# Finishing of layer 2 in groups of seven tiles, deeper token gathers for the experts, and one stage for node rows and walk tables

## The diff under test

`node_pass` and `edge_pass` become `first_pass`: layer norm goes in parts of ten tiles ahead of the rows, and pieces of the table work are done by VectorE and TensorE after given tiles. In `finish_layer2` groups of seven tiles pass from the loads (three buffers) through ScalarE (self loop), GpSimd (add), VectorE (sum, statistics), ScalarE (normalization), TensorE; x and y are stored group by group, and logits are kept once in a group. In `expert_pass` there are six buffers of tokens instead of four, an expert's weights are loaded when those before are in, and the totals are added before the next tokens are copied.

```diff
-def node_pass(nc, k, d):
+def first_pass(nc, k, d):
...
+        XP = 10
+        XPARTS = [(c, min(c + XP, NT)) for c in range(0, NT, XP)]
+        TABLES = [(j, n) for j in range(SJ) for n in range(3)]
+        T_ENDS, T_WALK, T_WINDOWS, T_PLACE, T_TURN = 1, 4, 8, 12, 22
...
+                def store_tables(i):
+                    if i == 2:
+                        sp.wait_ge(windows_ready, 1)
+                        sp.dma_start(d["windows"].rearrange("(j p) -> j p", p=P), windows[:, :]).then_inc(tables_out, 16)
+                    if i == 4:
+                        sp.wait_ge(places_ready, 1)
+                        sp.dma_start(d["places"].rearrange("(j p) e -> p j e", p=P), place_b[:, :, :]).then_inc(tables_out, 16)
...
+                    if t % XP == 0 and t // XP + 1 < len(XPARTS):
+                        root(t // XP + 1)
...
+                def prepare_norm(t):
+                    if t == 0:
+                        measure(1, range(*XPARTS[1]))
+                    c = t // XP + 2
+                    if c < len(XPARTS) and t % XP >= XP // 2:
+                        lo, hi = XPARTS[c]
+                        first = lo + 2 * (t % XP - XP // 2)
+                        measure(c, range(first, min(first + 2, hi)))
+                    c = t // XP + 1
+                    if c < len(XPARTS) and t % XP == 0:
+                        variances(c)
+                    if c < len(XPARTS) and t % XP == 2:
+                        inverse_roots(c)
+
+                def norm(t):
...
+                def edge_step(n):
+                    if n == 0:
+                        dve.wait_ge(edges_in, 16 * SJ)
+                        nc.vector.tensor_tensor(place[:, :, :], edges[:, :, 1:E + 1], spread(lift[:, :], 2, E), ALU.subtract)
+                    if n == 1:
+                        nc.vector.tensor_tensor(same[:, :, :], edges[:, :, 0:E + 1], edges[:, :, 1:E + 2], ALU.is_equal)
...
+                def edge_work(t):
+                    if t == T_ENDS:
+                        find_ends()
+                    if t == T_WALK:
+                        plan_walk()
+                    if t == T_WINDOWS:
+                        keep_windows()
+                    if T_PLACE <= t < T_PLACE + 8:
+                        edge_step(t - T_PLACE)
+                    if T_TURN <= t < T_TURN + len(TABLES):
+                        copy_table(t - T_TURN)
+                list_firsts()
+                measure(0, range(*XPARTS[0]))
+                variances(0)
+                find_rows()
+                attention_weights()
+                inverse_roots(0)
+                for t in range(U):
+                    norm(t)
+                for t in range(NT):
+                    dve.wait_ge(multiplied, t + 1)
+                    nc.vector.tensor_copy(k["attn1"][:, t, :], pA[:, t % 2, 0:2 * HEADS1]).then_inc(a_copied, 1)
+                    if t + U < NT:
+                        norm(t + U)
+                    prepare_norm(t)
+                    edge_work(t)
...
+                def edge_work(t):
+                    if t == T_ENDS + 2:
+                        pe.wait_ge(ends_ready, 1)
+                        nc.tensor.matmul(ends, k["ones"][:, :], diag[:, :], start=True, stop=True).then_inc(ends_out, 1)
+                    if t == T_WALK + 3:
+                        pe.wait_ge(walk_ready, 1)
+                        nc.tensor.transpose(turned_w, at_window[:, :], k["ident"][:, :]).then_inc(windows_turned, 1)
+                    if T_TURN <= t < T_TURN + len(TABLES):
+                        q = t - T_TURN
+                        j, n = TABLES[q]
+                        if q == 0:
+                            pe.wait_ge(tables_ready, 1)
+                            pe.wait_ge(windows_ready, 1)
+                        if q >= 2:
+                            pe.wait_ge(table_copied, q - 1)
+                        for u in range(TPS):
+                            last = nc.tensor.transpose(tables[q % 2][:, u * P:(u + 1) * P], (place, last_one, src)[n][:, j, u * P:(u + 1) * P],
+                                                       k["ident"][:, :])
+                        last.then_inc(table_turned, 1)
...
-        y = m.sb("y", [P, NT, D])
-        basein = m.sb("basein", [P, U, D])
-        rows = m.sb("rows", [P, U, ROW2])
+        base = m.sb("base", [P, 3, U, D])
+        rows = m.sb("rows", [P, 3, U, ROW2])
+        y = m.sb("y", [P, 2, U, D])
...
+                load_rows(0)
+                load_rows(1)
+                for g in range(TRIPS):
+                    store_x1(g)
+                    if g >= 1:
+                        store_y(g - 1)
+                    if g + 2 < TRIPS:
+                        load_rows(g + 2)
+                store_y(TRIPS - 1)
...
+                for t in range(NT):
+                    g, j = t // U, t % U
+                    pool.wait_ge(self_weighed, t + 1)
+                    nc.gpsimd.tensor_tensor(base[:, g % 3, j, :], rows[:, g % 3, j, 0:D], base[:, g % 3, j, :], ALU.add).then_inc(self_added, 1)
...
+                def weigh(t):
+                    g, j = t // U, t % U
+                    act.wait_ge(base_in[g % 3], 32 * (g // 3 + 1))
+                    row = rows[:, g % 3, j, 0:D]
+                    nc.scalar.activation(row, row, ACT.Copy, scale=k["self_share"][:, t, 0:1]).then_inc(self_weighed, 1)
+
+                for t in range(2 * U):
+                    weigh(t)
+                root(0)
+                for g in range(TRIPS):
+                    norm(g * U)
+                    norm(g * U + 1)
                     for j in range(U):
-                        act.wait_ge(y_ready, i * U + j + 1)
-                        nc.scalar.copy(y[:, i * U + j, :], ycur[:, j % 2, :]).then_inc(y_kept, 1)
-                        after(act, y_turned, i * U + j + 1)
-                        after(act, gated, i * U + max(j - 1, 0))
-                        nc.scalar.copy(yT[:, j % 2, :, :].rearrange("p k n -> p (k n)"), pT[:, j % 2, 0:D]).then_inc(yT_ready, 1)
+                        copy_turned(g * U + j)
+                        if j + 2 < U:
+                            norm(g * U + j + 2)
+                        if g + 2 < TRIPS:
+                            weigh((g + 2) * U + j)
+                        if j == 2 and g + 1 < TRIPS:
+                            root(g + 1)
...
+                residual(0)
+                scales(0)
+                for g in range(1, TRIPS):
+                    residual(g)
+                    if g >= 2:
+                        keep_logits(g - 2)
+                    scales(g)
+                keep_logits(TRIPS - 2)
+                keep_logits(TRIPS - 1)
...
-    SX = 4
+    SX = 6
...
+                    if e == 1:
+                        sp.wait_ge(x_turned, 2)
+                    if e >= 2:
+                        sp.wait_ge(weights_in[e - 1], 32)
+                        sp.sem_inc(experts_in, 1)
                     sp.dma_start(w1[:, e, :, :], d["fw1"][e].rearrange("(k p) h -> p k h", p=P)).then_inc(weights_in[e], 16)
                     sp.dma_start(w2[:, e, :, :], d["fw2"][e].rearrange("(c p) o -> p c o", p=P)).then_inc(weights_in[e], 16)
                     if e == 0:
                         sp.dma_start(b2[:, :, :], d["fb2"].partition_broadcast(P)).then_inc(bias_in, 16)
-                for e in range(NEXP):
-                    sp.wait_ge(weights_in[e], 32)
-                    sp.sem_inc(experts_in, 1)
+                        sp.wait_ge(weights_in[e], 32)
+                        sp.sem_inc(experts_in, 1)
+                sp.wait_ge(weights_in[NEXP - 1], 32)
+                sp.sem_inc(experts_in, 1)
...
+                    if t >= 1:
+                        add_total(t - 1, expert[t - 1])
                     if t + 2 < TT:
                         copy_tokens(t + 2)
-                    if t >= 1:
-                        add_total(t - 1, expert[t - 1])
```

More of the change, by code:

```diff
@@ L146, in _ @@
             nc.gpsimd.tensor_copy(k["count"][:, :], count_i[:, :])
-def node_pass(nc, k, d):
+def first_pass(nc, k, d):
     with ExitStack() as ctx:
-        m = Memory(nc, ctx, "node")
+        m = Memory(nc, ctx, "first")
         x = m.sb("x", [P, NT, D])
@@ L180, in node_pass @@
[L180 to L300, removed]
-                for t in range(NT):
-                    b = t % 2
-                    if t + 1 < NT:
-                        if t >= 1:
-                            pe.wait_ge(turned_out, t)
-                        turn(t + 1)
-                    pe.wait_ge(turned_out, t + 1)
-                    if t >= 2:
-                        pe.wait_ge(h_copied, t - 1)
-                        pe.wait_ge(a_copied, t - 1)
-                    for kk in range(DK):
-                        nc.tensor.matmul(pH[:, b, :], xT[:, t % U, kk, :], w1[:, kk, :], start=(kk == 0), stop=(kk == 1))
-                    for kk in range(DK):
```

(208 more changed lines are left out.)

309 lines of the change are left out of this document (150 added, 159 removed).

## The program it belongs to

```python
xn = layernorm(x)
h1 = prelu(gat(xn, edges + self loops, heads=4, out=128, concat=True))
z = gat(h1, edges + self loops, heads=1, out=256)        # softmax over each node's edges
x = x + z + linear_attention(xn)
y = layernorm(x)
top_w, top_i = top_k(y @ Wg + bg, 2)                     # 8 experts
w = softmax(top_w)
out = x + sum over the 2 experts e of w_e * (gelu(y @ W1[e] + b1[e]) @ W2[e] + b2[e])
```

## The kernel as it stood

| | |
|---|---|
| time, median of 3 | 6074.43 us |
| profiled execution; its span | 6074.89 us; 6073.2 us |
| mean granted clock of TensorE (1 is full) | 0.846 |
| TensorE / VectorE / ScalarE / GpSimd busy | 73% / 54% / 46% / 58% |
| node rows; walk tables | 0 to 161 us; 161 to 230 us |
| walks and finishing of layer 1 | 230 to 4780 us |
| finishing of layer 2, to its token lists | 4780 to 5043 us |
| experts | 5043 to 6073 us |
| idle of TensorE before the up-projections, released by SyncE (L1856) | 33.7 us |

### Profiler output for the unedited kernel

One profiled execution on the slowest core, in us unless ns is written; L12 is line 12 of the kernel. 1 busy time (PEld: TensorE's weight loads), 2 busy tenths in 40 slices (PEclk: granted clock), 3 DMA queues, 4 the chain that ended last, 5 costly groups with the idle time before them and its releaser, 6 DMA issues. The chain is left out here.

```text
span 6073.2 us, 86394 instructions
## 1 busy us (share of the span) xinstructions
PE 4404.4 (73%) x20831; PEld 3240.0 (53%) x20831; DVE 3263.1 (54%) x8933; ACT 2788.6 (46%) x8556; POOL 3514.6 (58%) x3659
## 2 busy tenths in 40 slices
PE   7288888888888888646666666666655256988997
PEld 4266666666666667534444444444444144656665
DVE  3377767777777777745454555554544463222222
ACT  2276666767666777334444444433333121222222
POOL 0377777777777775047777777777777201333332
PEclk9699988999989999768787877777777658999999
DMA  4688888888888886345555555556665333111111
GB/s 161 175 244 237 238 238 242 243 240 245 240 238 243 244 242 188 105 127 141 142 141 141 142 142 141 139 148 167 167 167 158 108 98 137 44 44 43 44 45 33
DMA packets 689328, 975.28 MB, mean 161 GB/s; under 512 B 390218, under 2 KB 482216, under 8 KB 688606
## 3 DMA queue, kind: packets, MB, share of 16 engines
q0 software_dynamic: 228304, 716.77, 41.3%
q1 hardware_dynamic: 459998, 252.19, 15.0%
q10 hardware_dynamic: 560, 1.05, 0.0%
HBM read 899.62 MB, written 64.56 MB: 159 GB/s over the span
## 5 line engine op out<-in xcount | busy, mean ns | idle before, releaser
L806 POOL DMA_INDIRECT walk_ring<-s_h,walk_index x3320 | 3195.7, 963 | 1354.7 <-issue 931.4
L967 PE MATMUL walk_pM<-walk_ring,walk_hit 128*128 128x262 f32 (+1 forms) x9960 | 2774.3, 432 | 12.3 <-ACT walk_ring L831 7.6
L967 PEld LDWEIGHTS walk_pM<-walk_ring,walk_hit 128*128 128x128 f32 x9960 | 2037.1, 212 | 417.5 <-issue 71.0
L831 ACT ACTIVATE walk_ring<-walk_ring 128x128 f32<-128x128 f32 (+1 forms) x6640 | 2134.3, 414 | 5.4
L1197 DVE TENSOR_TENSOR acc<-walk_pM,acc 128x520 f32 (+1 forms) x1494 | 833.3, 558 | 591.6 <-PE walk_pM L967 570.5
L821 ACT ACTIVATE walk_ring<-walk_gap 128x40 f32<-128x40 f32 (+1 forms) x249 | 54.1, 258 | 1907.8 <-DVE walk_gap L1159 1907.8
L871 PE MATMUL walk_pC<-all_ident,walk_best 128*84 128x128 f32 (+1 forms) x166 | 62.2, 375 | 1063.4 <-DVE walk_best L1115 965.5
L871 PEld LDWEIGHTS walk_pC<-all_ident,walk_best 128*84 128x84 f32 (+1 forms) x166 | 20.7, 125 | 1125.8 <-issue 1125.8
L1164 DVE TENSOR_TENSOR walk_hit<-walk_pK,walk_meta 128x512 f32<-128x512 f32 x830 | 560.8, 676 | 12.1 <-PE walk_pM L967 0.5
L1897 ACT ACTIVATE expert_hT<-expert_pG,expert_b 128x128 f32<-128x128 f32 x840 | 228.3, 382 | 724.4 <-PE expert_pG L1967 724.3
L1115 DVE TENSOR_TENSOR walk_best<-walk_ring,walk_dt 128x40 f32<-128x40 f32 (+1 forms) x249 | 47.1, 216 | 861.3 <-DMA walk_ring<-s_h,walk_index 861.3
(11 more groups left out here) (308 smaller groups left out, 4031.9 us busy)
## 6 DMA issues: line engine op xcount, KB each, us to landing
walk_hitT<-s_places SPq DMA_DIRECT2D x166, 640.0 KB, 6.6
walk_ring<-s_h,walk_index POOLq DMA_INDIRECT x3320
expert_w<-in_fw_dram SPq DMA_DIRECT2D x16, 1024.0 KB, 13.1
walk_goal<-walk_target SPq DMA_DIRECT2D x830, 6.0 KB
walk_goal<-walk_target SPq DMA_DIRECT2D x830, 1.5 KB
walk_xk<-s_xT SPq DMA_DIRECT2D x98, 128.0 KB, 2.7
walk_resets<-s_resets SPq DMA_DIRECT2D x415, 20.0 KB
s_h<-node_h_out SPq DMA_DIRECT2D x7, 1056.0 KB, 4.3
```

Source lines behind the costliest of these rows:

```text
L806: pool.indirect_dma_start(ring[:, r % RS, t, :], None, table, bass.IndirectOffsetOnAxis(ap=index[:, r % TS, t:t + 1], axis=0)).then_inc(ro ...
L831: last = nc.scalar.activation(row, row, ACT.Copy, scale=ring[:, r % RS, t, at + FH:at + FH + 1])
L967: last = nc.tensor.matmul(pM[:, b, a, 0:WIDE], hit[:, (r * CGROUPS + g) % HBUF, t % GROUP, :], ring[:, r % RS, t, a * HALF_ROW:a * HALF_RO ...
```

## Measured

The edit saved 4.7% of the run time.

| | before | after |
|---|---|---|
| time, median of 4 runs each, same chip | 6084.08 us | 5799.72 us (5790.27 to 5809.18) |
| ratio, 95% interval | | 0.953 (0.9496 to 0.9564), about 286 us less |
| span of the profiled execution | 6073.2 us | 5788.6 us |
| mean granted clock of TensorE | 0.846 | 0.855 |

The account below looks back on a forecast made before the run. Three stages, each with its own limit; TensorE sets the pace in the experts and, at the lower clock, in the finishing. Terms 80 + 25 + 85 + 50 = 240 us less, so 5835 us; range 5780 to 5900.

Parts of the forecast that it names:

- 0.8 us a tile for this wait, 80 us: Expert tiles: with gathers five tiles ahead TensorE's wait for token rows goes, 105 tiles, -80 us (65 to 90).
- The start of the experts, 25 us net of slower first tiles: Expert stage start: first expert released after 2 MB, not all sixteen loads; other loads slow first tiles; -25 us.
- Finishing of layer 2, -85 us: Finishing of layer 2: phases overlap in groups, leaving TensorE about 75 us plus about 30 us for ends; -85 us.
- First stage, -50 us: First stage: rows start some 15 us sooner, tables go under them, for 12 us of transposes and short stalls; -50 us.
- The way to a slower kernel: Denser experts lose the full clock, some 300 us of matmuls take twice as long, about 6130 us; chance of slower 0.01.

## Review

### Why the prediction was right, and which of its terms were not

**The main cause of the gain**, the largest of three, is the token gather of the expert stage, which came too late by a little in almost every tile. Six token buffers instead of four, alone and in the kernel before, made it 123 us faster (0.9797 of the time), out of some 285 us of the whole change. With four buffers kept, and GpSimd issuing the token gather ahead of the gather of the totals, it was 117 us faster: the gather had been standing in the queue behind the landing of the previous store. The forecast named this wait and its cause, and both runs bear it out. The other half came from the finishing of layer 2 and the first stage (78.7 and 58.5 us by the traces): with both changed and the old expert stage put back, the kernel was 142 us faster than before. How each of the two gains is read from the traces and was not taken apart by runs.

The Trainium skill ("DMA: Bandwidth & Descriptors", Two DMAs through the same engine are not ordered) has the issuing engine wait for the first DMA's semaphore before a DMA that reads what the first wrote. This is why the gather of the totals must wait for the store, and the gather of tokens need not. The trace agrees as far as it goes: before the change GpSimd stood idle for these stores for 187.2 us in 104 waits. The same page (Anatomy of one DMA) gives an estimate of about 2.0 us fixed cost to a DMA, mostly the receipt of its last write; the trace agrees roughly: 2.5 us from issue to landing for the store and 2.7 for the token gather, of some 130 KB each.

**The term that was mis-sized most: 0.8 us a tile for this wait, 80 us.** The forecast took the idle time of one tile of the timeline, 0.76 us, for all tiles. Six buffers alone measured 126.7 us less in the expert tiles. Two things were left out. The mean wait was higher than that of the tile read: 96.3 us in 99 waits, 0.97 us each, the longest 3.3 us. And a wait costs more than its idle time, here 0.27 us more, mostly since work that would have run under the end of the matmuls before then starts after them. A total over the stage was to be had from the trace before, and so was the distance from one tile to the next.

**The start of the experts, 25 us net of slower first tiles: the start was right, the net was not.** The forecast had the first expert released after its own 2 MB of weights, instead of after all sixteen loads. The first up-projection came 26.2 us sooner in the changed kernel. But the remaining 14 MB of weights then ran beside the first tiles. In the kernel before with this change alone, 17.4 of 27.1 us were given back and the time did not change (1.0003, 0.9985 to 1.0021). In the changed kernel the tiles took 873.2 us, against 859.3 with six buffers as the only change, so 13.9 us were given back and about 12 us are left. The waits of the changed kernel from 4950 to 5000 us show what the loads slow: no longer the tokens, but the read-modify-write of the totals. The columns are total us, times, longest.

```profile
POOL expert_total L1994 <- DMA out_dram<-expert_total,all_token_out: 19.8, 5, 6.0
...
DVE expert_total L2048 <- DMA expert_total<-out_dram,all_token_in: 17.3, 5, 5.9
```

Undisturbed, GpSimd waited 1.69 us for such a store. The timeline (start us, duration us, what, idle time before it) shows how this reaches TensorE:

```profile
4958.77 0.48 DVE L2048 SCALAR_TENSOR_TENSOR expert_total<-expert_out,expert_xin,expert_total 128x256 f32<-128x256 f32 x1 [5.70 <-DMA expert_total<-out_dram,all_token_in]
4959.17 0.42 DVE L2031 COPY expert_xT<-expert_pX 128x256 f32<-128x256 f32 x1
...
4959.88 5.39 PE L2083 MATMUL expert_pH<-expert_w,expert_xT 128*128 x8 [3.53 <-issue]
```

In the new order VectorE adds the totals before it copies the next tokens, so the late totals hold up the copy that the up-projection needs. The profile names nothing that ended TensorE's wait, but it starts 0.29 us after that copy has ended (4959.17 + 0.42 = 4959.59). Three such waits of TensorE take 8.0 us (3.53, 3.66 and 0.80). Two of the up-projections behind them took 5.39 us instead of 3.60, with a granted clock of 0.83 from 4960 to 4980 us. Together that is 11.6 of the 13.9 us. The forecast had no price for the new order. Alone, in the kernel before, the new order brought some 21 us (0.9965). With six buffers alone TensorE had no wait for tokens left, so there is nothing more for it to gain there. Whether the old order would have avoided these waits was not run.

With too little for the wait and too much for the release, the expert stage came to 105 us in the forecast and to 139 us on the chip.

**Finishing of layer 2, -85 us: -78.7 us.** The forecast said that the phases would overlap and that TensorE, at a granted clock of 0.50 (1.2 GHz), would then need about 75 us plus 30 for the ends. The overlap came, but 118 us passed instead of 105. The first transposes start 24.0 us after the first load. From there to the last logit it takes 93.9 us (70 us before, when the matmuls ran without such gaps), in which TensorE is busy for 62.1 us and idle for 31.1 us: 27.3 us for ScalarE's copy of the transposes, up to 6.9 us a time, and 3.8 us for its normalization. ScalarE itself waits 44.8 us for rows by DMA, and a copy that TensorE needs stands behind such a wait:

```profile
4768.90 0.51 ACT L1701 ACTIVATE finish_rows<-finish_rows,all_self_share 128x256 f32<-128x256 f32 x1 [6.34 <-DMA finish_rows<-s_h]
4769.31 0.35 ACT L1695 COPY finish_yT<-finish_pT 128x256 f32<-128x256 f32 x1
...
4769.72 1.02 PE L1742 MATMUL finish_pG<-finish_wg,finish_yT 128*128 128x8 f32 x4 [5.72 <-ACT finish_yT L1695]
```

So the term left out is this wait between the groups. It is of the same kind as the one in the experts: rows for a later group stand in an engine's queue ahead of work that is due now. With the old expert stage put back, the finishing took 115.8 us, so this gain does not depend on the rest.

**First stage, -50 us: -58.5 us.** The forecast had the node rows start 15 us sooner and the table work go under them, at a price of 12 us of transposes and of short stalls. The rows start 12.6 us sooner (TensorE's first transposes at 29.6 us, 42.2 before). Of the 75 us from the end of the rows (161 us) to the walks (235.9 us), about 8 us are left, 67 us less. But from there to their last matmul the rows took 139.5 us instead of 118.3, so the tables cost them 21.2 us. Some 8 us of that are the tables' transposes on TensorE, and 11.7 us are waits of TensorE for ScalarE's copy of the turned rows, 0.2 us before. The longest comes where the tables are stored beside the rows:

```profile
131.93 0.37 ACT L320 COPY first_xT<-first_pT 128x256 f32<-128x256 f32 x1 [8.00 <-DMA s_xT<-first_xT]
...
132.35 3.78 PE L553 MATMUL first_pH<-first_w,first_xT 128*128 128x512 f32 x4 [6.10 <-ACT first_xT L320]
```

The four matmuls behind that wait took 3.78 us, 1.88 elsewhere: the granted clock had fallen (0.66 from 130 to 140 us). By its own parts the forecast is 15 + 69 (from 161 to 230 us) - 12 = 72 us, so it put the short stalls at some 22 us without saying so. Measured it is 12.6 + 67.1 - 21.2 = 58.5 us, the stalls and the transposes together costing less than that.

**Not a step of the forecast:** the walks took 8.7 us less. Their code is unchanged; in seven traces of kernels with the same walks they took from 4525.6 to 4566.2 us. That spread is far more than 8.7 us, so the difference is not put down to the change.

**The way to a slower kernel did not come.** With TensorE busy without a gap from 5000 to 5700 us the granted clock stayed at 1.00 (2.4 GHz), where the forecast saw a risk of some 300 us of matmuls at half of it.

**The sum was short by 45 us.** The expert tiles brought 32.8 us more than forecast, the first stage 8.5, the walks 8.7 and the start of the experts 1.2; only the finishing brought less, by 6.3 us. So the range was not kept by large errors that cancel, but by being wide enough for the one that was mis-sized.

### What to carry to other kernels

A read-modify-write through DMA and a prefetch that share one issuing queue make a loop: the prefetch inherits the landing time of the store. Issue what depends on nothing first, or go deeper; both ended the wait here. Size such a wait by its total over the stage, and by the distance from one tile to the next, not by the idle time of one tile. In an engine's program, put what waits for a transfer behind the work that other engines need now; in the changed kernel ScalarE's copy of the transposes and VectorE's copy of tokens still stand behind such waits. A load moved off the start of a stage is worth its wait only as far as the tiles beside which it then runs don't wait for small transfers.

### What the runs showed of the hardware

VectorE's sum of the residual got slower in the finishing, where GpSimd now adds rows. The same instruction took 478 ns on average before and 686 ns after. The timeline of the changed kernel shows when (start, duration of the whole group, count):

```profile
4719.84 10.90 POOL L1672 TENSOR_TENSOR finish_base<-finish_rows,finish_base 128x256 f32<-128x256 f32 x14 [9.78 <-ACT finish_rows L1701]
```

```profile
4720.60 6.12 DVE L1765 SCALAR_TENSOR_TENSOR finish_base<-acc,all_rdenom,finish_base 128x256 f32<-128x256 f32 x7 [10.96 <-POOL finish_base L1672]
...
4732.87 2.86 DVE L1765 SCALAR_TENSOR_TENSOR finish_base<-acc,all_rdenom,finish_base 128x256 f32<-128x256 f32 x7
```

Beside GpSimd's additions seven of them took 6.12 us, 0.87 each; once GpSimd had stopped (4719.84 + 10.90 = 4730.74), 2.86 us, 0.41 each. Both instructions read two tensors from SBUF. The Trainium skill ("SBUF — State Buffer", Who interferes with whom) has such pairs contend: a VectorE instruction with two SBUF inputs and a GpSimd instruction that reads SBUF share a read interface, and the later one blocks. The trace agrees: VectorE's instruction took 958 ns at most, against a median of 480, and GpSimd's 912 ns at most, against 733. On the whole stage it costs at most 49 x 0.2 = 10 us of VectorE, which is not what the stage waited for in the groups shown. The new finishing was not run without GpSimd's additions, so what it costs in time stays open.
